# A new order of the sync queue and of GpSimd's splits around the end of the self attention, and operand stacks loaded in six transfers instead of nine

**Trace summary.** How to read it: one execution, slowest core, us unless ns; L and a number is a source line. 1 busy time by engine, 2 the same in 40 slices (tenths; PEclk the granted TensorE clock), 3 DMA queues, 4 the chain that set the end, 5 groups by cost and what they waited for, 6 DMA issues and landing times.

```text
span 320.0 us, 4433 instructions; the slowest of 8 cores (306.6 to 320.0 us)
## 1 busy us (share of the span) xinstructions
PE 244.0 (76%) x1502; PEld 113.2 (35%) x1502; DVE 222.7 (70%) x293; ACT 188.9 (59%) x379; POOL 178.2 (56%) x190
## 2 busy tenths in 40 slices
PE   0674989989859396897969999997699860874592
PEld 0451867867626132221212232221123320332250
DVE  0384575868787497679987889992431786999773
ACT  1452669776777202374637777778267989796310
POOL 5748195589530630469891000899623677794821
PEclk9997899999957867597879999999699796678878
DMA  7994007638659573134497526383210310000011
GB/s 177 298 335 156 27 0 194 220 116 285 169 149 323 163 182 101 60 102 95 147 265 255 149 69 182 106 293 106 66 46 24 103 36 0 0 1 0 0 68 66
DMA packets 18489, 41.05 MB, mean 128 GB/s; under 512 B 5313, under 2 KB 8801, under 8 KB 16289
## 3 DMA queue, kind: packets, MB, share of 16 engines
q1 hardware_dynamic: 17522, 34.21, 36.3%
q0 software_dynamic: 944, 6.55, 6.3%
HBM read 33.27 MB, written 7.41 MB: 127 GB/s over the span
## 4 chain that ended last, share of the span: by engine, by line
PE 29%; POOL 21%; DVE 13%; DMA 13%; SPq 9%; ACT 8%; issue 7%; POOLq 0%; DVEq 0%; ACTq 0%
PE sums L1157 6%; PE bank L1176 6%; DMA scratch_c_part<-a_c_part 5%; PE wide L1131 5%; SPq L855 4%; DMA stage<-in_wvT 3%; DVE stage L1442 3%; PE wide L1917 3%; PE sums L1955 3%; DVE b_smax L1044 3%; DVE b_smax L1036 2%; POOL stage L1455 2%; POOL c_w L1457 2%; DMA c_head_rden<-scratch_rden 2%; DMA scratch_x_part<-a_x_part 2%
## 5 line engine op out<-in xcount | busy, mean ns | idle before, releaser
L992 ACT ACTIVATE b_prob<-bank 128x512 f32<-128x512 f32 x128 | 72.0, 598 | 40.9 <-PE bank L1176 39.7
L1044 DVE TENSOR_REDUCE b_smax<-wide 128x2 f32<-128x1024 f32 x48 | 57.5, 1219 | 9.8 <-PE wide L1131 8.7
L1176 PE MATMUL bank<-b_xs,b_cs 98*128 98x512 bf16 x128 | 47.5, 426 | 0.8 <-ACT b_prob L992 0.5
L1157 PE MATMUL sums<-b_prob,b_vT 128*32 128x256 f32 (+1 forms) x448 | 42.1, 450 | 0.4 <-ACT b_heads L972 0.4
L1131 PE MATMUL wide<-b_cs,b_xs 96*128 96x512 bf16 x96 | 32.2, 420 | 5.8 <-DVE b_smax L1044 2.8
L387 ACT ACTIVATE a_prob<-wide,a_neg_max 128x128 f32<-128x128 f32 x64 | 22.6, 405 | 5.0 <-DVE a_neg_max L493 5.0
L604 PE MATMUL bank<-a_w_hi,a_xT_hi 128*128 128x512 f32 x48 | 14.6, 428 | 12.9 <-ACT a_w_hi L348 11.3
L1917 PE MATMUL wide<-c_w,c_xqT 128*128 128x512 bf16 x64 | 19.5, 463 | 5.0 <-ACT c_h_act L1669 2.2
L1500 POOL TENSOR_TENSOR c_x<-c_head_rden 128x512 f32<-128x512 f32 x4 | 7.2, 1792 | 28.0 <-DMA c_head_rden<-scratch_rden 28.0
L1036 DVE TENSOR_REDUCE b_smax<-bank 128x1 f32<-128x512 f32 x32 | 20.3, 685 | 3.3 <-PE bank L1117 3.2
L1176 PEld LDWEIGHTS bank<-b_xs,b_cs 98*128 98x128 bf16 x128 | 11.2, 104 | 31.4 <-ACT b_prob L992 14.0
(11 more groups left out here) (196 smaller groups left out, 523.1 us busy)
## 6 DMA issues: line engine op xcount, KB each, us to landing
stage<-in_w2T SPq DMA_DIRECT2D x4, 1024.0 KB, 10.8
stage<-in_w1T SPq DMA_DIRECT2D x4, 1024.0 KB, 8.5
stage<-in_w2T POOLq DMA_DIRECT2D x4, 1024.0 KB, 6.0
b_cs<-scratch_c_part SPq DMA_DIRECT2D x48, 64.0 KB, 3.0
scratch_heads<-b_heads SPq DMA_DIRECT2D x8, 256.0 KB, 3.9
scratch_c_part<-a_c_part SPq DMA_DIRECT2D x12, 128.0 KB
scratch_x_part<-a_x_part SPq DMA_DIRECT2D x12, 128.0 KB
b_xs<-scratch_x_part SPq DMA_DIRECT2D x8, 192.0 KB, 3.1
```

The source lines that it names most:

```text
L992: act.activation(prob[k % 8][:, :], e_ps[bank_of(UNITS * b + k)][:, :], ACT.Exp, scale=0.25).then_inc(exp_done, 1)
L1044: dve.tensor_reduce(smax[g][:, :, j, qc], m_ps[u % 2][:, :, :], AX.X, ALU.max, negate=True).then_inc(max_done, 1)
L1157: last = pe.matmul(av_ps[2 * XD * h:2 * XD * (h + 1), cols], vT[b % 2][:, lc, XG * g + h, :], prob[(XG * n + 2 * j + e) % 8][:, cols], sta ...
L1176: pe.matmul(e_ps[bank_of(UNITS * b + 2 * u + e)][:, :], cs[p][g][0:ROWS, 2 * e + j, lc * P:(lc + 1) * P], xs[p][g][0:ROWS, 2 * e + j, :], ...
```

**Old kernel.**

| what | value |
| --- | --- |
| time, median of 3 | 322.68 us (322.03 to 322.91) |
| the profiled execution | 321.83 us, span 320.0 us on its slowest core |
| spans of the eight cores | 306.6 to 320.0 us |
| PE, DVE, ACT, POOL busy | 244.0, 222.7, 188.9, 178.2 us |
| VectorE: `norm_x1` of entry 2 begins | 110.63 us, after 4.11 us idle |
| VectorE: last `vare` before it | 105.17 us, 0.15 us long |
| GpSimd: the power for it begins | 110.04 us |
| TensorE: first score of the cross attention | 124.95 us, after 0.33 us idle |
| VectorE: `norm_x1` of entry 3, first pair of maxima | 127.32 us, 128.64 us |

**Computes.**

```python
x = layernorm(x + self_attention(x))          # 16 heads of 32, causal, rotary q and k
x = layernorm(x + cross_attention(x, ctx))    # 8 heads; q = x, k = v = ctx, each seen as
                                              # (heads, 16, 512): scores 512 x 512 over 16 rows
x = layernorm(x + ffn(x))                     # 512 -> 2048 -> 512, ternary weights, 8-bit activations
```

**Change tried.** In the sync queue the loads of w2's second half move ahead of the context load of step 2, w1's first half moves from behind the context load of step 3 ahead of it, and w1's second half moves from step 4 to step 3. The stacks were loaded at the end of steps 3 and 4, both halves of one entry at a time. Now entry 0's first half is loaded at the end of step 3, its second half in step 4 between the context's and x1's stores, and both halves of entry 1 in step 5, behind entry 3's context stores and ahead of entry 2's x1 stores. A half's context bands are fetched by 3 transfers instead of 6; a band that occurs three times is read with a repeated source. On GpSimd the split of entry 3's context and the folding of the weight sums come after `power` and `split_x1` of entry 2 instead of before them. NB is 4.

```diff
-C_BANDS = ((0, 0, 1), (1, 0, 1), (2, 0, 1), (3, 1, 1), (4, 1, 1), (5, 2, 1))
+C_BANDS = ((0, 0, 3), (3, 1, 2), (5, 2, 1))
...
-        ffn_at = {1: (0, 1), 2: (2, 3), 3: (4, 5), 4: (6, 7)}
+        ffn_first = {2: (2, 3), 3: (4, 5)}
+        ffn_then = {1: (0, 1), 3: (6, 7)}
         for t in range(1, NB + 3):
             if t < NB:
                 load_xT(t)
+            for i in ffn_first.get(t, ()):
+                load_ffn(i)
             if t - 1 < NB:
                 load_ctx(t - 1)
-            for i in ffn_at.get(t, ()):
+            for i in ffn_then.get(t, ()):
                 load_ffn(i)
...
                 load_x(t - 2)
                 store_parts(t - 2, "c_part", c_split, c_part, cpart_st)
+            if t == NB:
+                load_stacks(0, 1)
+            if t == NB + 1:
+                load_stacks(1, 0)
+                load_stacks(1, 1)
             if t == NB + 2:
                 store_max(0, 0)
                 store_max(0, 1)
             if 0 <= t - 3 < NB:
                 store_parts(t - 3, "x_part", x1_split, x1_part, part_st)
                 store_x1(t - 3)
-            if 0 <= t - 3 < 2:
-                for g in range(2):
-                    load_stacks(t - 3, g)
+            if t == 3:
+                load_stacks(0, 0)
...
-            if on(2):
+            if on(2) and t <= NB:
                 split_ctx(t - 2)
...
-            if t == NB + 1:
-                prepared.sums(pool)
             if on(3):
                 power(t - 3)
                 split_x1(t - 3)
+            if t == NB + 1:
+                split_ctx(t - 2)
+                prepared.sums(pool)
...
+            for band, part, n in C_BANDS:
+                src = scratch["c_part"][bass.ds(b * (PARTS * P) + part * P, P), :].rearrange(
+                    "(r h) q -> r h q", h=XH)
+                again = src[:, XG * g:XG * (g + 1), :].unsqueeze(0).broadcast_to([n, XD, XG, D])
+                sp.dma_start(cs[p][g][XD * band:XD * (band + n), :, :], again).then_inc(stack_ld[p][g], 16)
```

More of the change, by code:

```diff
@@ L849, in load_stacks @@
             sp.wait_ge(sems["cpart_st"], 16 * PARTS * (b + 1))
[L851 to L856, removed]
+            for band, part, n in X_BANDS:
+                src = scratch["x_part"][bass.ds(b * (PARTS * P) + part * P, n * P), :].rearrange(
+                    "(r h) q -> r h q", h=XH)
+                sp.dma_start(xs[p][g][XD * band:XD * (band + n), :, :],
+                             src[:, XG * g:XG * (g + 1), :]).then_inc(stack_ld[p][g], 16)
+            for band, part, n in C_BANDS:
+                src = scratch["c_part"][bass.ds(b * (PARTS * P) + part * P, P), :].rearrange(
+                    "(r h) q -> r h q", h=XH)
+                again = src[:, XG * g:XG * (g + 1), :].unsqueeze(0).broadcast_to([n, XD, XG, D])
+                sp.dma_start(cs[p][g][XD * band:XD * (band + n), :, :], again).then_inc(stack_ld[p][g], 16)
         def store_max(b, g):
```

**Predicted.** Bound by a ring: GpSimd splits, the sync queue stores, GpSimd waits for the landing, VectorE and TensorE for GpSimd. Some 6.7 us gained in self attention, mostly lost at the queue, leave 1.8: 322.7 - 1.8 = 320.9 us, range 317.6 to 323.6.

**Effect.** Change in run time: +7.0%.

The changed kernel takes 344.98 us (median of 4 runs, 343.04 to 347.63) against 322.36 us (median of 4, 321.27 to 322.91). The ratio is 1.070, with a 95% interval from 1.060 to 1.081: it is slower by about 22.6 us. The profiled execution took 343.04 us, with a span of 341.2 us on its slowest core.

The account below looks back on a forecast made before the run.

Parts of the forecast that it names:

- faster as the likeliest side: Whole kernel: faster by over 0.3%, chance 0.61; within 0.3% had 0.22 and slower by over 0.3% had 0.17.
- The stack transfers: First operand stack, which holds TensorE for 2.68 us: three transfers fewer, at 2.72 us for six, bring it 1.4 us forward.
- The waits for GpSimd: Self attention: GpSimd's splits, held 3.40 and 13.99 us by stores, get free, so waits of TensorE and VectorE shrink.
- TensorE's wait of 1.26 us: TensorE waiting on GpSimd's split of entry 1's context: goes, since the weights queued ahead of the stores leave earlier.
- the 4.1 us that the prediction counted: Entry 2's power runs once its variance is there: about 4.1 us of VectorE's idle time and TensorE's 4.79 us go.
- Giving it back at the sync queue: Queue waits for entry 3's context split to near 110.5 us, delaying x1's and the maxima's stores; only 1.8 us is saved.
- strongest other side: Context split ends 3 us later, pushing stack transfers, x1 and maxima's stores past before: 324 us; slower by over 0.3%, 0.17.

**Why the prediction was wrong.**

The forecast was 320.9 us, with 317.6 to 323.6 as the range, and faster as the likeliest side. The kernel took 345.0 us, against 322.4 before.

**The stack transfers: the step that failed.** The change loads the context bands of an operand stack by three transfers with a repeated source instead of six. The prediction counted them only by their issue (three transfers fewer bring the first stack 1.4 us forward) and took for granted that they would land like the old ones. The issue saved half of that, 2.02 us for three instead of 2.75 for six. The landing was the failure: TensorE could use the first stack about 9 us after the last issue, against 3.2 us before, and at 92.35 us instead of 89.72. This is the main cause of the measured outcome. With only the six transfers of 16 rows put back, the ratio to the kernel before falls from 1.070 to 1.017; with only the new loads put into the kernel before, it takes 341.6 us (one run) instead of 323.3. The mechanism is the outermost dimension. In the changed kernel the source is 3 (or 2) repeats of 16 rows, and while it drains the 16 DMA engines are busy 0.11 to 0.14 of the time, about two engines; the two such transfers of a half leave 7 completion events, where each transfer of 16 rows leaves 16. With the 16 rows outermost and the repeats second, the same 192 KB lands in 3.9 us and the kernel takes 329.8 us, as with the six transfers (329.1). By the Trainium skill ("DMA: Bandwidth & Descriptors", "Why a DMA increments its semaphore by 16 and not by 1") a DMA runs on the largest number of engines up to 16 that divides the slowest non-1 dimension of both access patterns, which makes 3 and 2 engines here and 16 for 16 rows; its "Rules for kernel authors" name a leading repeat of c copies as a case in which the whole DMA is confined to at most c engines. By that rule the trace agrees, with its share of two engines, with the 7 completion events and with the variant that has the rows outermost.

**What queues behind such a transfer.** The prediction had no term for it. The first score of the cross attention needs the score maxima, which the same queue sends. Their transfer, 4 KB, took 8.33 us, for its last completions came 4 to 5 us after the others, which fits two late engines, and TensorE waited 18.80 us ahead of the first score. In the whole run it waited 30.7 us for the maxima's transfers, three times. With the six transfers put back one wait is left, of 11.8 us, and it belongs to the order of the queue (below); the other two, 11.9 us together, and some 7 us of the first went with the repeated source. So loads that are not urgent themselves cost time where something small and urgent follows them in the same queue.

**The waits for GpSimd: right.** The context split of entry 1 isn't held any more, TensorE's wait of 1.26 us went, and entry 2's power runs as soon as its variance is there: from entry 2's variance to entry 3's the changed kernel takes 16.80 us instead of 21.33, near the 4.1 us that the prediction counted. Its sum was 6.7 us, of which 1.4 for the first stack. In the changed kernel the late first stack takes most of it back, and the self attention's last variance comes 1.4 us earlier, at 125.08 instead of 126.50. With the six transfers put back, on a core at a granted clock of 0.885, it came 9.0 us earlier, at 117.47, more than the sum.

**Giving it back at the sync queue: right in kind, too small.** The prediction let the queue wait for entry 3's context split to about 110.5 us, the x1 store leave near 121 us and VectorE's norm run at 125.5, and kept 1.8 us. With the six transfers put back, the same core at 0.885 had 110.31, 122.97 and 126.53 us, and the pairs of maxima started at 128.72 us against 128.64 before: nothing was kept. On the slowest core of that run, at a mean clock of 0.814, the split's store left only at 116.62 us, TensorE waited 11.8 us, and the kernel took 329.1 us against 323.3, and when both were timed again on the same chip 331.4 against 322.2. The prediction had named this, a split that ends 3 us later, as its strongest other side, with 324 us; the term was 6 us instead of 3. It had read its times from one core, at a clock of 0.875. In the changed kernel itself the store left at 118.12 us, and the twelve stack transfers behind it took 7.2 us to issue (120.10 to 127.29), where 5.5 to 6 were counted. That the new chain feels the clock more, since it now begins with TensorE's output projection of entry 2 where the old one began with the landing of a store, is argued from the order and wasn't tried.

**Was that wait the rest of the loss?** Yes. With the six transfers put back and the store of entry 3's context parts moved behind the x1 stores in the sync queue, the kernel took 322.4 us on the chip where it took 331.4 without the move and the kernel before 322.2. The 9.0 us are the wait: the pairs of maxima start at 126.99 instead of 135.93 us. On another chip, with cores at a clock near 0.89, the same variant took 316.0 us against 320.1, a ratio of 0.982 (the medians alone make 0.987), and with the store left where it was but GpSimd splitting entry 3's context ahead of entry 2's power again 316.1 us, 0.988. So with both faults repaired the change is worth 1 to 2% there, more than the 1.8 us (0.6%) that the prediction kept, and nothing that the runs show on the chip where many cores are near 0.82. Why the gain is lost at the lower clock was not traced, as there is no profile of the kernel before at that clock.

**What to carry to other kernels.**

Count a transfer by its landing, not by its issue, and before merging several into one look at what its outermost dimension becomes: repeat counts of 3 and 2 there cost 18 us in this kernel, and the same transfers with 16 rows outermost cost nothing against the unmerged ones (329.8 us and 329.1). When an engine's work is moved back to free something urgent, look at who waits for the moved work in an in-order queue, and what small, urgent transfers stand behind that wait. Here moving the one store that has to wait behind those that don't was worth 9 us of 331.

**What the runs showed of the hardware.**

A transfer of 4 KB took 8.33 us, and for the last 5.5 us of it 86 to 89% of the DMA engines' time was unused: 28 of the 32 completion events of it and its neighbour had come by 136.21 us, and the last 4 only between 140.84 and 141.60, which fits the two engines on which the transfers ahead of them sat. A source that names its rows three times is read at little cost: 192 KB landed in 3.9 us, and 192 KB of distinct rows in 3.5. On one chip the mean granted clock of cores running the same program in the same execution differed between 0.81 and 0.89, and with it the self attention's end, by 6 us: with the six transfers put back, the last variance came at 123.8 us on a core at 0.814 and at 117.5 us on one at 0.885.
